# The last product's second contraction half in seven block products, with shared accumulation banks

**Trace summary.** The page is one execution under the profiler, slowest core; times in us unless marked ns, Lnnn a source line. Parts: engine busy times, 40 slices in busy tenths (PEclk is TensorE's granted clock), DMA queues, the critical chain, the costliest instruction groups (busy, mean ns, idle before and its releaser), DMA issues.

```text
span 2121.8 us, 27720 instructions; the slowest of 8 cores (2096.1 to 2121.8 us)
## 1 busy us (share of the span) xinstructions
PE 2012.4 (95%) x9478; PEld 969.7 (46%) x9478; DVE 1139.2 (54%) x1466; ACT 892.8 (42%) x885; POOL 373.5 (18%) x383
## 2 busy tenths in 40 slices
PE   3777999999999999999999999998899999999996
PEld 3775344444444444444444444443344444444443
DVE  6997102013778875555643543497344435566655
ACT  3885666664222226675644544422111212222210
POOL 0000001000333442333310000253111111111111
PEclk7977789999999999999999999998999999999998
DMA  9998979996999979999996977847976869887762
GB/s 303 328 336 258 296 249 318 333 318 206 283 288 302 298 239 295 308 304 313 286 291 217 313 253 249 298 155 192 212 208 182 206 190 271 231 252 225 225 202 89
DMA packets 220183, 547.69 MB, mean 258 GB/s; under 512 B 114220, under 2 KB 114220, under 8 KB 180780
## 3 DMA queue, kind: packets, MB, share of 16 engines
q1 hardware_dynamic: 140476, 345.05, 54.7%
q0 software_dynamic: 33488, 116.96, 17.9%
q10 hardware_dynamic: 46080, 83.91, 11.1%
HBM read 416.33 MB, written 106.43 MB: 246 GB/s over the span
## 4 chain that ended last, share of the span: by engine, by line
PE 81%; DMA 6%; DVE 5%; ACT 2%; issue 2%; DVEq 2%; SPq 1%; ACTq 0%; POOLq 0%
PE ps L828 51%; PE ps L904 13%; PE ps L853 11%; PE ps L884 2%; DMA stg<-w1B 2%; PE ps L815 1%; DMA stg<-w2T 1%; DMA stg<-h_scr 1%; DVEq L1125 1%; PE ps L742 1%; DMA w2q_scr<-stg 1%; SPq L574 1%; PE ps L767 1%; ACT stg L1275 1%; ACT qx L1270 1%
## 5 line engine op out<-in xcount | busy, mean ns | idle before, releaser
L828 PE MATMUL ps<-wq,qx 128*128 128x512 fp8e4 x5536 | 1206.9, 381 | 3.6 <-DVE sh L1124 2.4
L828 PEld LDWEIGHTS ps<-wq,qx 128*128 128x128 bf16 x5536 | 544.1, 98 | 665.6 <-issue 38.7
L1282 ACT ACTIVATE i<-stg,th 128x2048 int16<-128x2048 f32 x132 | 262.3, 1998 | 232.8 <-DVE wq L1014 81.5
L1275 ACT ACTIVATE stg<-stg 128x2048 f32<-128x2048 f32 x120 | 228.9, 1913 | 62.7 <-DMA stg<-w2T 25.7
L1124 DVE TENSOR_TENSOR sh<-ps,sh 128x512 f32<-128x512 f32 x154 | 106.0, 688 | 275.7 <-PE ps L828 175.4
L1014 DVE TENSOR_SCALAR wq<-i 128x2048 fp8e4<-128x2048 int16 x88 | 117.9, 1341 | 204.5 <-ACT i L1282 203.9
L1371 ACT ACTIVATE sh<-ps,sx 128x512 f32<-128x512 f32 x154 | 104.5, 679 | 170.2 <-PE ps L828 124.9
L853 PE MATMUL ps<-at,qx 128*128 128x512 fp8e4 x704 | 164.2, 387 | 11.5 <-ACT sh L1371 8.1
L1294 ACT ACTIVATE i<-stg,hsq 128x1408 int16<-128x1408 f32 x64 | 93.6, 1462 | 173.8 <-DMA stg<-h_scr 165.2
L1432 ACT ACTIVATE sh<-at,hsd 128x512 f32<-128x512 f32 x64 | 46.1, 720 | 255.8 <-DVE at L1235 255.8
L904 PE MATMUL ps<-wq,qx 128*128 128x512 fp8e4 x640 | 150.2, 382 | 0.0
(11 more groups left out here) (137 smaller groups left out, 1717.8 us busy)
## 6 DMA issues: line engine op xcount, KB each, us to landing
stg<-w2T SPq DMA_DIRECT2D x88, 1024.0 KB, 9.6
stg<-w1B SPq DMA_DIRECT2D x84, 1024.0 KB, 11.6
stg<-w3B SPq DMA_DIRECT2D x84, 1024.0 KB, 11.4
stg<-h_scr SPq DMA_DIRECT2D x64, 704.0 KB, 6.3
h_scr<-sh ACTq DMA_DIRECT2D x154, 256.0 KB, 8.3
at<-x POOLq DMA_DIRECT2D x27, 1024.0 KB, 10.4
at<-bc_scr POOLq DMA_DIRECT2D x64, 384.0 KB, 10.7
at<-part_scr POOLq DMA_DIRECT2D x16, 1024.0 KB, 7.5
```

Source lines behind the costliest of these rows:

```text
L828: ins = pe.matmul(bank(u)[:], qx[:, t * C + c * 128:t * C + (c + 1) * 128], wq_s((m, hb))[:, c * HB:(c + 1) * HB], start=(c == 0), stop=(c ...
L1275: sc.activation(stg_s(p), stg_s(p), AF.Abs, accum_out=mcol(p)).then_inc(s_pc, 1)
L1282: sc.activation(i16_s(n), stg_s(p), AF.Copy, scale=wscale(PIECES[p][1])).then_inc(s_pc, 1)
```

**Old kernel.**

| what | value |
|---|---|
| median of three runs | 2122.79 us |
| profiled execution, its slowest core's span | 2121.8 us (cores 2096.1 to 2121.8) |
| TensorE matmul busy | 2012.4 us (95%) |
| VectorE busy | 1139.2 us (54%) |
| ScalarE busy | 892.8 us (42%) |
| GpSimd busy | 373.5 us (18%) |
| DMA | 547.69 MB, mean 258 GB/s |
| share of the ending chain: TensorE, first half of the last product | 11% (L853) |
| share of the ending chain: TensorE, second half and output projection | 13% (L904), 2% (L884) |

**Task.**

```python
xn = layernorm(x)
z = layernorm(xn) @ in_proj.T            # 2048 x 96
u = silu(conv3(z)); y = selective_scan(u) # 16 states
s = y @ out_proj.T + xn                  # 2048 x 2048
# FFN with activations of 8 bits and ternary weights
h = silu(q8(xn) @ q(w1).T) * (q8(xn) @ q(w3).T)   # 2048 x 5632
f = q8(h) @ q(w2).T                      # 2048 x 2048, contraction 5632
out = x + s * silu(f)
```

**Change tried.** The second half of the contraction is cut into quads and seven products like the first. Products now add up in shared banks: P1, P6, P5 and P3 of a quad accumulate in one bank, P7 and P4 in a second, P2 has a third, and the bank is copied or added out between them (`start` is set only for P1, P2, P7). P3 and P4 of a quad are issued among the next quad's products. In the first half ScalarE copies four of the bank states out, and VectorE adds three. The weights of the second half lie in HBM as before; all 22 chunks are loaded while the first half runs, the last two in half pieces. The late differences are made in column halves on VectorE (T1 first half, T2, T4) and GpSimd (T1 second half, T3 in place of C12) around the change from one half to the other. The epilogue goes block by block: ScalarE computes the normalised x and silu, VectorE adds the projection and multiplies, GpSimd adds x and stores.

```diff
-    def product(q, i, lhs, rhs):
-            for c in range(QH):
-                ins = pe.matmul(ps[m % NPS][:], lhs[:, c * 128:(c + 1) * 128], ...
-                                start=(c == 0), stop=(c == QH - 1))
+        def product(q, i, bk, before, lhs, rhs):
+            ...
+                wait_read(*before)
             for c in range(QH):
+                ins = pe.matmul(bk(q)[:], lhs[:, c * 128:(c + 1) * 128],
                                 rhs(c)[:, (q % 2) * 512:(q % 2 + 1) * 512],
+                                start=(c == 0 and i in (P1, P2, P7)),
+                                stop=(c == QH - 1),
+                                skip_group_check=i not in (P1, P2, P7))
...
-        for v in range(4 * NT):
-            ...
-            for k in range(KH):
-                ...
-                ins = pe.matmul(bank(v)[:], lhs[:, c * 128:(c + 1) * 128],
-                                w2c(KH + k)[:, cols], start=(k == 0), stop=(k == KH - 1))
+        for per in range(NQA + 1):
+            q, p = per, per - 1
+            P, late = q // 2, q >= NQD
+            if q < NQA:
+                ...
+                product(q, P1, bkA, (q - 2, P3) if q >= 2 else None, Ah(P, 0, 0),
+                        C11 if late else B11)
+            if p >= NQD:
+                out_proj(p, E_22)
+            if q < NQA:
+                product(q, P2, bkB, (q - 2, P2) if q >= 2 else None, Ah(P, 0, 1),
+                        C21 if late else B21)
+            if p >= 0:
+                pe.wait_ge(s_sf, 4 * (p // 2) + 4)
+                product(p, P3, bkA, (p, P5), S(3), C22 if p >= NQD else B22)
+            if q < NQA:
+                if late:
+                    out_proj(q, E_11)
+                    if q < NQD + 2:
+                        pe.wait_ge(s_u2, QH * (q - NQD + 1))
+                pe.wait_ge(s_sf, 4 * P + 2)
+                product(q, P6, bkA, (q, P1), S(1), T2)
+            if p >= NQD:
+                out_proj(p, E_12)
+            if p >= 0:
+                ...
+                product(p, P4, bkC, (p, P7), Ah(p // 2, 1, 1), T4)
+            if q < NQA:
+                ...
+                product(q, P7, bkC, (q - 2, P4) if q >= 2 else None, S(2),
+                        C12 if late else T3)
+            if p >= NQD:
+                out_proj(p, E_21)
+            if q < NQA:
+                ...
+                product(q, P5, bkA, (q, P6), S(0), T1)
...
+        def t2_late(i, e):
+            c = slice(e * 512, (e + 1) * 512)
+            if e == 1:
+                v.wait_ge(s_v1, i + 1)
+            v.tensor_tensor(T2(i)[:, c], C22(i)[:, c], T1(i)[:, c], ALU.subtract,
+                            saturate=False).then_inc(s_u2, 1)
...
+        for q in range(NQD, NQA + 1):                    # VectorE
+            p = q - 1
+            if q < NQA:
+                if q % 2 == 0:
+                    pair_sums(q, range(3))
+                ...
+                add_part(q, P1, E_11, bkA)
+            ...
+            if p >= NQD:
+                add_proj(p, E_22)
+            if q < NQA:
+                add(q, P2, pt(q, E_11), bkB)
...
+        def unit_out(v):                                 # GpSimd
+            q, e = OUT[v]
+            t, cb = out_tile(q, e)
+            g.wait_ge(s_ev, v + 1)
+            g.tensor_tensor(rr(v), rr(v), xo(q, e), ALU.add).then_inc(s_ra, 1)
+            g.wait_ge(s_ra, v + 1)
+            g.dma_start(out=dr["out"][...], in_=rr(v)).then_inc(s_o[v % NRR], 16)
+            if q + 2 < NQA:
+                g.dma_start(out=xo(q, e), in_=dr["x"][...]).then_inc(s_xl[ct(q, e)], 16)
```

More of the change, by code:

```diff
@@ L213, with out_tile @@
 NQD = 2 * NP2
+NQA = 2 * NQD
 P1, P6, P2, P7, P5, P3, P4 = range(1, 8)
[L215 to L228, removed]
+E_21, E_22, E_12, E_11 = range(4)
+PERIOD = ((P1, 0), (P2, 0), (P3, 1), (P6, 0), (P4, 1), (P7, 0), (P5, 0))
+MF = {}
+AC = {}
+DV = {}
+for _per in range(NQA + 1):
+    for _i, _lag in PERIOD:
+        _q = _per - _lag
+        if not 0 <= _q < NQA:
+            continue
+        MF[_q, _i] = len(MF) + 1
+        if _q < NQD and _i in (P1, P6, P5, P3):
+            AC[_q, _i] = len(AC) + 1
+        elif _i != P7:
+            DV[_q, _i] = len(DV) + 1
+        if _i == P5:
+            DV[_q, P7] = len(DV) + 1
+READY = {E_11: P2, E_12: P3, E_21: P4, E_22: P7}
+OUT = []
+for _per in range(NQD, NQA + 1):
+    if _per < NQA:
+        OUT.append((_per, E_11))
+    if _per > NQD:
+        OUT += [(_per - 1, E_12), (_per - 1, E_21)]
+    if _per < NQA:
+        OUT.append((_per, E_22))
+VN = {x: i for i, x in enumerate(OUT)}
+NV = len(OUT)
+RR_T, GG_T = (3, 7, 1, 2, 0), (5, 6, 4)
+NRR, NGG = len(RR_T), len(GG_T)
+def out_tile(q, e):
+    P = (q - NQD) // 2
+    return 2 * P + (e in (E_21, E_22)), q % 2 + 2 * (e in (E_12, E_22))
 def h_tile(n):
@@ L416, in build_core_program @@
     B22 = lambda i: w2c(QH + i)[:, 1024:2048]
[L418 to L424, removed]
+    C11 = lambda i: w2h(KH + i, 0)
+    C12 = lambda i: w2h(KH + i, 1)
+    C21 = lambda i: w2h(KH + QH + i, 0)
+    C22 = lambda i: w2h(KH + QH + i, 1)
+    ct = lambda q, e: 4 * (q % 2) + e
+    xo = lambda q, e: at[:, 24 * KB + ct(q, e) * HB:24 * KB + (ct(q, e) + 1) * HB]
+    pt = lambda q, e: at[:, ct(q, e) * HB:(ct(q, e) + 1) * HB]
+    gg = lambda v: gs(GG_T[v % NGG])
+    rr = lambda v: gs(RR_T[v % NRR])
+    cs = lambda q, e: gs(ct(q, e))
     ps = [es.enter_context(nc.psum_tensor(f"ps{i}", [128, 512], F32)) for i in range(8)]
     bank = lambda i: ps[i % NB]
+    bkA = lambda q: ps[q % 2]
+    bkC = lambda q: ps[2 + q % 2]
+    bkB = lambda q: ps[4 + q % 2]
     s_cst = SEM("s_cst")
@@ L481, in build_core_program @@
     s_w2l = SEM("s_w2l")
-    s_w2x = SEM("s_w2x")
     s_mf = SEM("s_mf")
@@ L485, in build_core_program @@
     s_ac = SEM("s_ac")
-    s_pa = [SEM(f"s_pa{i}") for i in range(2)]
-    s_pl = [SEM(f"s_pl{i}") for i in range(2)]
-    s_cb = SEM("s_cb")
+    s_pa = [SEM(f"s_pa{i}") for i in range(8)]
+    s_pl = [SEM(f"s_pl{i}") for i in range(8)]
+    s_xl = [SEM(f"s_xl{i}") for i in range(8)]
+    s_x0 = [SEM(f"s_x0{i}") for i in range(8)]
     s_po = SEM("s_po")
+    s_pr = SEM("s_pr")
+    s_nm = SEM("s_nm")
+    s_xn = SEM("s_xn")
     s_g = SEM("s_g")
     s_ev = SEM("s_ev")
-    s_xo = [SEM(f"s_xo{i}") for i in range(2)]
-    s_o = [SEM(f"s_o{i}") for i in range(2)]
+    s_ra = SEM("s_ra")
+    s_o = [SEM(f"s_o{i}") for i in range(NRR)]
+    s_u1 = SEM("s_u1")
+    s_v1 = SEM("s_v1")
+    s_u2 = SEM("s_u2")
+    s_u3 = SEM("s_u3")
+    s_u4 = SEM("s_u4")
     NCST = 10
@@ L552, in turn_h @@
             sy.wait_ge(s_q2, NQ + n + 1)
-            if n % 4 == 0 and P >= 2:
-                sy.wait_ge(s_mf, pair_done(P - 2))
+            if P >= 2 and n % 4 == 0:
+                sy.wait_ge(s_mf, MF[2 * P - 4, P3])
+            if P >= 2 and n % 4 == 3:
+                sy.wait_ge(s_mf, MF[2 * P - 3, P4])
             if n < 4:
@@ L588, in _ @@
         for n in range(7, NHP):
[L589 to L594, removed]
             turn_h(n)
@@ L597, in _ @@
                 load_h(n + 2)
-        for i in range(2):
-            sy.wait_ge(s_o[i], 64 * (NT // 2))
+        for i in range(NRR):
+            sy.wait_ge(s_o[i], 16 * len(range(i, NV, NRR)))
     @blk.gpsimd
@@ L719, in _ @@
[L719 to L723, removed]
-        for v in range(4 * NT):
[L725 to L730, removed]
+                k, h = KH + N_RB + (q - 1) // 2, (q - 1) % 2
@@ new lines, in _ @@
+                g.dma_start(out=w2h(k, h), in_=dr["w2q_scr"][k][:, h * 1024:(h + 1) * 1024]
+                            ).then_inc(s_w2l, 16)
+            g.wait_ge(s_dv, DV[q, P2])
+            store_part(q, E_11)
+            if q >= 1:
+                g.wait_ge(s_ac, AC[q - 1, P3])
+                store_part(q - 1, E_12)
+                if q == NQD - 1:
+                    for i in range(4):
+                        t3_late(i, 0)
+                g.wait_ge(s_dv, DV[q - 1, P4])
+                store_part(q - 1, E_21)
+                if q == NQD - 1:
+                    for i in range(4, QH):
+                        t3_late(i, 0)
@@ new lines, in _ @@
+            g.wait_ge(s_dv, DV[q, P7])
+            store_part(q, E_22)
+        g.wait_ge(s_mf, MF[NQD - 1, P5])
+        for i in range(6):
+            t1_late(i)
+        g.wait_ge(s_ac, AC[NQD - 1, P3])
+        store_part(NQD - 1, E_12)
+        for i in range(6, QH):
+            t1_late(i)
+        g.wait_ge(s_dv, DV[NQD - 1, P4])
+        store_part(NQD - 1, E_21)
+        g.drain()
+        for i in range(QH):
+            t3_late(i, 1)
+        for w in range(NV):
+            unit_out(w)
@@ L860, in _ @@
         pe.wait_ge(s_t3, QH)
[L861 to L875, removed]
@@ L1227, in _ @@
-        for i in range(2):
-            v.wait_ge(s_pa[i], 64 * NP2)
-        for w in range(4 * NT):
-            t, cb = w // 4, w % 4
-            cols = slice(cb * 512, (cb + 1) * 512)
-            if cb == 0:
```

(224 more changed lines are left out.)

194 lines of the change are left out of this document (78 added, 116 removed).

**Estimate beforehand.** TensorE was taken to set the pace from 1480 us. From 2122.8 us, 38.0 for removed matmuls and 3 at the change of halves came off, 10 of waits and 1 of tail were added: 2093 us, range 2078 to 2112.

**Outcome.** The edit cost 0.79% of the run time.

The changed kernel takes 2143.77 us (median of 21 runs), the kernel before 2123.74 us in the same comparison: ratio 1.0079, 95% interval 1.0048 to 1.0109. It is slower by 0.8%, some 17 us, although TensorE has 38 us less to do. (Ratios leave disturbed runs out; medians don't.)

The account below looks back on a forecast made before the run.

Parts of the forecast that it names:

- 38 us from 176 fewer matmuls: Second contraction half of the last product: 1232 block matmuls instead of 1408, at 0.216 us each, take 38.0 us off the path.
- I expect TensorE to wait about 10 us in all there: Late quads with weight differences: VectorE some 25 us long in two; TensorE waits about 10 us, clock dip included.
- The sum of the differences: Second half's weight differences: VectorE makes 55 of 512 columns, about 50 us, falling into four quads of 17 to 20 us.
- 1.87 us for 1024 columns, halved for each difference: Price of VectorE's late weight differences: each 512-column operation takes half of 1.87 us.
- In later quads VectorE needs 13 of 20 us and should keep up: Quads after the four with weight differences: VectorE's other work takes 13 of 20 us, so it should keep up.
- slow case: Every late quad: bank reads, small transfers and GpSimd additions late; TensorE waits 3.5 us in each of 16, 56 against 38.
- 3 us given back: Change between the contraction halves: it gets lighter, giving back 3 us of TensorE's idle time and slow group there.
- 1 us longer at the end: Tail of the kernel: longer by 1 us, since GpSimd now makes the last addition.

**Why the prediction was wrong.**

The main cause of the slower kernel: where the first half of the contraction gives way to the second, 22 weight differences stand in VectorE's program ahead of a bank read that TensorE waits for; TensorE then waits for the last set of differences (`T4`) as well; and GpSimd's own differences slow VectorE down meanwhile. The runs that show it have copies in place of the DMA transposes and the projection's weights loaded early. There, leaving out all 88 differences took the kernel from 0.9953 to 0.9767 of the time before (39 us), and TensorE's stretch from the first block product to the last projection from 635.1 to 598.7 us. Leaving out GpSimd's 33 alone took it to 0.9889 (14 us, with intervals that overlap) and the stretch to 611.7 us (23 us, on all eight cores).

**38 us from 176 fewer matmuls: right.** With the differences and the late load taken away the kernel was 37 us faster than the kernel before with the same copies; on the two cores with next to no waits the stretch itself was 38.4 us shorter (593.5 against 631.9).

**"I expect TensorE to wait about 10 us in all there": the step that failed.** TensorE waited 34.3 us for VectorE when nothing else held it, and its clock stood low behind the waits: the 22 matmuls behind the first one took 7.2 us where such a group otherwise shows 4.9. The sum of the differences was not the error: about 50 us were forecast for VectorE's 55, and in the trace they took 52. Two other things were. First, they were set against the length of a quad, as if VectorE's bank reads could still come in between; but its program has two reads, 22 differences, the cast of two pieces and three sums of the pair in a row ahead of the read that the sixth product (P6) of the first quad of the second half waits for. From the first difference to that read it took 38 us, and TensorE was there after 19. What counts is the order, followed backwards from the read, not the load of the period. Second, 1.87 us for 1024 columns, halved for each difference, was a mean of two prices. In the trace of the kernel before four of these eleven operations took 2.98 us each with GpSimd at work and seven took about 1.2 alone, as here two of either kind:

```profile
1425.28 5.96 DVE L1048 TENSOR_TENSOR qx<-at,qx 128x1024 fp8e4<-128x1024 fp8e4 x2
...
1445.87 2.35 DVE L1048 TENSOR_TENSOR qx<-at,qx 128x1024 fp8e4<-128x1024 fp8e4 x2
```

The 22 that stood ahead of the read took 1.16 us each and not 0.94. For the cast (0.52 us alone, 4.27 there) and the sums (0.89 alone, up to 1.6 there) the forecast had no slowdown at all. With GpSimd's differences left out TensorE still waited 14.1 us: so the order alone explains more than the forecast 10, and GpSimd's part adds 20.

By the Trainium skill, page "SBUF — State Buffer", section "Who interferes with whom", a VectorE instruction with two inputs in SBUF contends with a GpSimd instruction that reads SBUF, and one with at most one such input doesn't, unless it runs in a performance mode that uses two ports. The trace agrees where it can tell: the differences and the sums have both inputs in SBUF and took 1.23 us instead of 0.62 and 1.6 instead of 0.89, while the reads of a bank, with one, kept their 0.69 us. The cast has one too and was the one slowed most; no run shows in which mode it ran.

**The load of the projection's weights: missing from the sum.** It was in the code. Its place in SBUF holds weights that the third product (P3) of the first half's last quad reads, and that product now comes among the products of the next quad; right behind it stands the first projection. On the slowest core ScalarE issued the load 5 us after it had read that product's bank, behind four loads of x, and it landed after 23.2 us (8.1 us in the kernel before). TensorE waited 11.5 to 28.5 us for it, 17.9 on average. Alone it mattered little, since VectorE held the sixth product for as long: loaded early it gave 3 us. With the differences gone it cost 13 us by the traces and 25 by the times.

**"In later quads VectorE needs 13 of 20 us and should keep up": right, but not the only one to ask.** With the differences gone and `h` copied TensorE was busy 119.89 of 120 us there. With the real transposes the loads of `h` and the transposes landed in 12.7 and 18.3 us on the slowest core, in 8.5 to 9.6 and 8.0 to 9.9 on five others; TensorE waited 17.3 us for `h` on that core, 8.4 on average, and VectorE 29.7 us there for the partial sums. Replacing the transposes in both kernels took the cost of the change from 0.79% to 0.26% (which isn't clear of zero), most of it by bringing the cores together (the longest stretch of a core went from 685.2 to 638.3 us, the mean from 651.5 to 635.7). The forecast had this only as a remark on small transfers in its slow case. The time is that of the slowest core, so a delay that differs from core to core counts at its worst.

**The slow case, "about 2140 us": its number is near the measured one by luck.** It had 3.5 us of waits in each of 16 quads, 56 us, because VectorE, GpSimd and the small transfers would come late every time. Past the change of halves (behind 1820 us) TensorE's waits came to 12 us on average over the cores (3 to 28 us on a core); three quarters of its waits behind 1600 us were at the change.

**3 us given back and 1 us longer at the end: small, both of the wrong sign.** The waits at the change did not get lighter but were most of the loss. From the last projection to the end took 14.4 us before and 9.4 after, on average: VectorE used to come out of the last product three output blocks behind, and with half of the epilogue on ScalarE and GpSimd it no longer does.

What stays open: whether it is the count of 256 KB transfers, the higher rate of the transposes or both that made the transposes slow. The transfers alone, with copies for the transposes, landed in 4.4 to 6.0 us. Nor was the main cause tried with the transposes in place: that the differences and the load weigh the same there is argued from the waits, which are the same in kind (10.0 us for `T4` with and without transposes, 17.9 and 13.9 us for the load).

**What to carry to other kernels.**

When work is taken off the engine that sets the pace, what it used to cover comes to light: follow each of its remaining waits back through the program order of the engine that must release it, and add up what stands ahead there, rather than comparing loads per period. Preparation between two stages belongs where that engine has work that doesn't depend on it, and not on VectorE and GpSimd at once if both read SBUF (here 1.23 us instead of 0.62 for an operation). Two causes that lie over each other each look cheap or dear depending on the other; take them away singly and together before pricing one.

**What the runs showed of the hardware.**

- A VectorE cast of 128x1408 took 4.27 us instead of 0.52 when it met four GpSimd operations back to back: it ended 0.4 us behind the last of them. GpSimd didn't pay for the cast, its 128x512 differences took 1.06 us each beside it; it paid beside VectorE's differences, with 1.5 us each.
- A DMA transpose of a 128x1408 tile burdens its neighbours more than two copies of the same bytes in pieces of 256 bytes: with copies, 256 KB loads landed in 4.4 and 6.0 us instead of 11.6 and 11.5 on the slowest core, in 4.7 and 6.5 instead of 8.2 and 8.4 on core 0, and even the kernel before became 0.6% faster. How much a core suffers differs: the median transpose landed in 8.0 to 18.3 us on the eight cores, with the same program on each.
- In the changed kernel, between 1740 and 1760 us, in which a wait of 28.5 us ended, TensorE's granted clock was 0.54; after a wait of 5.5 us, 22 matmuls took 6.29 us instead of 4.75.
